# A graph kernel's adjacency matrix: edges sorted in two unequal pieces, each scattered to a matrix of its own, and added panel by panel in the first round

## What was changed

The edges are split: the first 32768 (two 128-wide blocks on 128 partitions, 8 levels, 120 compare steps, 16 turns) and the other 67232 (106 partitions by 640, 10 levels, 153 steps, 20 turns). There are two matrices in DRAM, both zeroed at the start. The first piece is sorted as before and scattered by 256 indirect DMAs to the first matrix. The second piece is sorted after it; there VectorE makes the masks itself (`ALU.is_gt`, into SBUF) and GpSimd has no part in it. Its 526 scatters go to the second matrix. The `join` is gone.

In round 0 SP loads each panel from both matrices, `rounds_sum` on VectorE adds them, and SP writes the sum back to the first matrix (`keep`), from which rounds 1 to 4 load. The second panel buffers overlay memory of the lists, so `EARLY` goes from 5 to 3, and `listed_at` places levels 4 to 8 in round 1 and 9, 10 and the final step in round 2.

```diff
+PIECES = ((128, 2, 8), (106, 5, 10))
+FIRST_EDGES = 128 * 2 * 128
 def edges_scalar(c, m, loaded, s, PS):
...
+        if not m.second:
+            edges_masks(c, m, s, PS, kind, block, where, n)
 def edges_order(v, m, s, PS, plan, i):
...
     ins.then_inc(s["keys"].sem, 1)
+    if m.second:
+        masks, _ = like(m.D[n % NK], old)
+        if n >= NK:
+            v.wait_ge(*s["swapped"](n - NK + 1))
+        for (a, b), k in zip(old, masks):
+            ins = v.tensor_tensor(k, a, b, ALU.is_gt)
+        ins.then_inc(s["mask"].sem, 1)
...
+NCELLS = (FIRST_EDGES // 128, (E - FIRST_EDGES + 127) // 128)
...
-EARLY = 5
+EARLY = 3
...
 def listed_at(l, q):
-    if q < 5:
-        level = EARLY + 1 + 5 * l + q
+    if l and q < 5:
+        level = EARLY + 1 + 5 * (l - 1) + q
         return level if level <= LAST_LEVEL + 1 else None
...
 def rounds_sync(q, a, m, s, hd, ADS, lm, li, SEGD, du, ce, regs):
...
+    def more(i):
+        r = i // 5
+        if i % 5 == 0:
+            q.wait_ge(ce["scattered0"].sem, regs[r])
+            q.wait_ge(ce["scattered1"].sem, regs[NG + r])
+        src, dst = sides(of_second, m.more[i % 2], i)
+        q.dma_start(dst, src).then_inc(s[f"more{i % 2}"].sem, 16)
+    def keep(i):
+        dst, src = sides(of_first, m.pan[i % NPAN], i)
+        q.dma_start(dst, src).then_inc(s[f"stored{i % NPAN}"].sem, 16)
...
+    for n in range(2):
+        q.wait_ge(*ce[f"first{n}"](LANDED[0][n]))
     for i in range(NPAN):
         panel(i)
+    q.wait_ge(*li["turned"](1))
+    q.wait_ge(*s["ht"](NB))
+    q.wait_ge(*s["brz"](1))
+    for i in range(2):
+        more(i)
     for i in range(NPANELS):
+        if i < FIRST_PANELS:
+            q.wait_ge(*s["summed"](i + 1))
+            keep(i)
...
         if i + NPAN < NPANELS:
             q.wait_ge(*s["panel_used"](i + 1))
+            if i < FIRST_PANELS:
+                q.wait_ge(*s[f"stored{i % NPAN}"](16 * (i // NPAN + 1)))
             panel(i + NPAN)
+        if i + 2 < FIRST_PANELS:
+            more(i + 2)
...
+def rounds_sum(v, m, s, q):
+    n = cols_of(q)
+    for i in range(5 * q, 5 * q + 5):
+        pan, more = m.pan[i % NPAN][:, :, 0:n], m.more[i % 2][:, :, 0:n]
+        v.wait_ge(*s[f"panel{i % NPAN}"](16 * (i // NPAN + 1)))
+        v.wait_ge(*s[f"more{i % 2}"](16 * (i // 2 + 1)))
+        v.tensor_tensor(pan, pan, more, ALU.add).then_inc(s["summed"].sem, 1)
...
+        for k, (ed, cm, SF, aidx) in enumerate(zip(eds, cms, SFS, AIDX)):
...
+            if k == 0:
+                edges_gpsimd(g, ed, es)
...
-        join([ce["cells"](2), ce["sf"](2), hd["zeroed"](16 * NZEROED)])
-        cells_gpsimd(g, SF, aidx, ce, AD)
+            g.wait_ge(*hd[f"zeroed{k}"](16 * NZEROED))
+            cells_gpsimd(g, ed, SF, aidx, ce, sc, ADS[k], "scattered" if k else "first", NCELLS[k])
```

More of the change, by code:

```diff
@@ L153, in network @@
             yield "T", "plain", 1 << i
-    for level in range(1, 11):
+    for level in range(1, levels + 1):
         yield "toN", level, 0
@@ L161, in network, with steps_of @@
             yield "T", "plain", 1 << i
-NSORT = 153
-NTURN = 20
+def steps_of(levels):
+    return 28 + sum(level + 7 for level in range(1, levels + 1)), 2 * levels
+NSORT, NTURN = steps_of(10)
 def halves(x, n, kind, block):
@@ L286, in edges_gpsimd @@
 def edges_gpsimd(g, m, s):
-    for i, (where, kind, block, n, turns, buf) in enumerate(weights_plan()):
+    for i, (where, kind, block, n, turns, buf) in enumerate(weights_plan(m)):
         if where in ("toN", "toT"):
@@ L317, in edges_tensor, with edges_masks, edges_scalar @@
         ins.then_inc(s["wt"].sem, 1)
-def edges_scalar(c, m, hd, s, PS):
-    c.wait_ge(*hd["edges"](48))
-    for where, kind, block, n, turns, buf in weights_plan():
+def edges_masks(c, m, s, PS, kind, block, where, n):
+    P, C = sized(m, where)
+    pairs, _ = halves(m.K[0][0:P], C, kind, block)
+    _, d = like(m.D[n % 2], pairs)
+    _, mask = like(PS[:, 4 + n % NMASK, :], pairs)
+    c.wait_ge(*s["diff"](n + 1))
+    if n >= NMASK:
+        c.wait_ge(*s["swapped"](n - NMASK + 1))
+    c.activation(mask, d, ACT.Relu).then_inc(s["mask"].sem, 1)
+def edges_scalar(c, m, loaded, s, PS):
+    c.wait_ge(*loaded)
+    for where, kind, block, n, turns, buf in weights_plan(m):
         if where in ("toN", "toT"):
@@ L372, in edges_swap @@
     new, _ = halves(m.W[where][1 - buf][0:P], C, kind, block)
-    masks, mask = like(PS[:, 4 + n % NMASK, :].bitcast(I32), old)
+    masks, mask = like((m.D[n % NK] if m.second else PS[:, 4 + n % NMASK, :]).bitcast(I32), old)
     v.wait_ge(*s["mask"](n + 1))
@@ L573, in due_tensor @@
     t.wait_ge(*s["held"](NG))
-    t.matmul(PS[:, 4, 0:NG], lhsT=cn.ones[0:112, :], rhs=m.held[0:112, :], start=True,
+    A, _, _ = PIECES[1]
+    t.matmul(PS[:, 4, 0:NG], lhsT=cn.ones[0:A, :], rhs=m.held[0:A, :], start=True,
              stop=True).then_inc(s["held_ps"].sem, 1)
@@ L1000, in rounds_gather @@
         i = (l * NG + q) * 5 + k
-        t.wait_ge(*s[f"panel{i % NPAN}"](16 * (i // NPAN + 1)))
+        if l:
+            t.wait_ge(*s[f"panel{i % NPAN}"](16 * (i // NPAN + 1)))
+        else:
+            t.wait_ge(*s["summed"](i + 1))
         if k == 0 and l * NG + q:
@@ L2693, in fresh, with twice @@
         return self.ctx.enter_context(self.nc.semaphore(f"{name}_{self.made}"))
+    def twice(self, counts, first, before):
+        if first is None:
+            return {name: Signal(self.fresh(name), 0) for name in counts}
+        return {name: Signal(first[name].sem, before[name]) for name in counts}
     def stage(self, counts, indirect=(), keep=()):
@@ L2767, in program @@
         lm = lists_memory(ar)
+        r.more.append(lm.room)
         late_top = ar.top
@@ L2806, in program @@
+        for n in range(2):
+            q.wait_ge(*hd[f"zeroed{n}"](16 * NZEROED))
         ro = sg.stage(dict.fromkeys(ROUNDS.split()))
```

330 lines of the change are left out of this document (182 added, 148 removed).

## The computation

```python
# inputs: src random, dst sorted ascending, dst = 3125 * u**2 (low nodes have many edges)
h = layernorm(x)
for i in range(5):
    m = h @ weight[i]
    msgs = m[src] * edge_weight[:, None]
    agg = segment_sum(msgs, dst, num_segments=3125)
    h = gru_cell(agg, h, w_ih, w_hh, b_ih, b_hh)   # r, z, n gates of a GRU
x = x + h
```

## The kernel as it stood

| | before |
|---|---|
| median of 3 runs | 5964.26 us (5962.94 to 5968.28) |
| profiled execution | 5959.86 us |
| its span, first to last instruction | 5958.5 us |
| TensorE busy | 4237.1 us (71%) |
| VectorE busy | 2620.9 us (44%) |
| ScalarE busy | 1804.9 us (30%) |
| GpSimd busy | 2385.9 us (40%) |
| mean granted TensorE clock | 0.848 of full |

### Profiler output for the unedited kernel

How to read it: one execution, slowest core, us unless ns; L and a number is a source line. 1 busy time by engine, 2 the same in 40 slices (tenths; PEclk the granted TensorE clock), 3 DMA queues, 4 the chain that set the end, 5 groups by cost and what they waited for, 6 DMA issues and landing times. The chain is left out here.

```text
span 5958.5 us, 61125 instructions
## 1 busy us (share of the span) xinstructions
PE 4237.1 (71%) x17122; PEld 2595.6 (44%) x17122; DVE 2620.9 (44%) x5608; ACT 1804.9 (30%) x3935; POOL 2385.9 (40%) x2863
## 2 busy tenths in 40 slices
PE   0111103458899999999999779577777767996793
PEld 0110101224445544545545356366666654664462
DVE  8888600224422222222223223655555568776435
ACT  4551000000101100101000321466666657995121
POOL 3336777777000000000000002577777755884124
PEclk8555556779999999999999888788889988997797
DMA  8001001121232232222322223477787764777123
GB/s 339 0 0 46 1 1 44 45 76 58 86 119 93 78 109 103 97 106 74 119 97 86 100 98 112 133 241 241 236 241 237 237 205 151 244 241 240 58 63 110
DMA packets 357160, 739.31 MB, mean 124 GB/s; under 512 B 78784, under 2 KB 178786, under 8 KB 337129
## 3 DMA queue, kind: packets, MB, share of 16 engines
q1 hardware_dynamic: 226361, 560.38, 26.9%
q0 software_dynamic: 76816, 147.75, 9.6%
q10 hardware_dynamic: 53664, 27.26, 1.6%
HBM read 537.00 MB, written 198.20 MB: 123 GB/s over the span
## 5 line engine op out<-in xcount | busy, mean ns | idle before, releaser
L1010 PE MATMUL PS<-mem 128*128 128x512 f32 (+1 forms) x3500 | 1364.2, 551 | 454.1 <-DMA mem<-adjacency 451.2
L1010 PEld LDWEIGHTS PS<-mem 128*128 128x128 f32 x3500 | 626.7, 191 | 1170.8 <-issue 717.3
L1859 POOL DMA_INDIRECT mem<-gat_rows,mem x832 | 816.1, 981 | 258.4 <-issue 232.0
L521 POOL DMA_INDIRECT adjacency<-mem x782 | 772.6, 988 | 281.4 <-issue 250.8
L1172 POOL TENSOR_TENSOR mem<-mem 128x256 f32<-128x256 f32 x25 | 17.5, 736 | 1769.5 <-DMA mem<-x 1769.5
L1118 DVE COPY mem<-PS 128x512 f32<-128x512 f32 (+1 forms) x35 | 21.8, 624 | 1319.5 <-PE PS L1010 1319.5
L1076 ACT ACTIVATE mem<-PS 128x512 f32<-128x512 f32 (+1 forms) x35 | 19.0, 543 | 1794.2 <-PE PS L1010 1794.2
L249 PE MATMUL PS<-mem 112*128 112x112 f32 (+3 forms) x462 | 101.7, 390 | 543.7 <-DVE mem L362 274.8
L2207 PE MATMUL PS<-mem 128*128 128x264 f32 x1660 | 461.8, 406 | 7.6 <-DVE mem L2164 5.8
L1902 PE MATMUL PS<-mem 128*128 128x256 bf16 x2496 | 388.6, 295 | 103.4 <-issue 103.2
L1940 ACT ACTIVATE mem<-PS,mem 128x256 f32<-128x256 f32 x832 | 424.7, 561 | 13.8
(11 more groups left out here) (392 smaller groups left out, 6762.3 us busy)
## 6 DMA issues: line engine op xcount, KB each, us to landing
mem<-adjacency SPq DMA_DIRECT2D x150, 1280.0 KB, 5.4
gathered_rows<-mem SPq DMA_DIRECT2D x416, 264.0 KB
mem<-gathered_rows SPq DMA_DIRECT2D x208, 528.0 KB, 4.6
adjacency<-mem SPq DMA_DIRECT2D x56, 800.0 KB, 20.8
mem<-edge_slots ACTq DMA_DIRECT2D x26, 1024.0 KB
mem<-w SPq DMA_DIRECT2D x32, 512.0 KB
mem<-gat_rows,mem POOLq DMA_INDIRECT x832
hidden_rows<-mem SPq DMA_DIRECT2D x25, 512.0 KB, 3.1
```

The costliest lines, as they stand in the source:

```text
L521: g.indirect_dma_start(AD[:, :], bass.IndirectOffsetOnAxis(ap=aidx[:, k:k + 1], axis=0), SF[:, k:k + 1], None).then_inc(s[f"scattered{n % ...
L1010: ins = t.matmul(PS[:, f, 0:n], lhsT=h[:, b, f * 128:(f + 1) * 128], rhs=m.pan[i % NPAN][:, j, 0:n], start=(b == 0), stop=(b == NB - 1))
L1859: g.indirect_dma_start(m.Dg[i % RING][:, k, j, :], None, HD[:, :], bass.IndirectOffsetOnAxis(ap=L.idxD[:, c:c + 1], axis=0)).then_inc(s[f" ...
```

## Measured

The edit saved 1.4% of the run time.

| | before | after |
|---|---|---|
| median of four runs | 5963.60 us (5961.78 to 5968.28) | 5882.16 us (5874.47 to 5891.75) |
| profiled execution | 5959.86 us | 5874.47 us |
| its span | 5958.5 us | 5873.1 us |
| mean granted TensorE clock | 0.848 | 0.894 |

The ratio after/before is 0.9863 (95% interval 0.9846 to 0.988): 81 us faster by the medians, 85.4 by the two profiled spans. The forecast gain was 130 us, the time 5834 us.

The account below looks back on a forecast made before the run. TensorE bounds rounds 1 to 4; before them come one sort, one scatter train and round 0's tail. Gain 210 - 29 - 51 = 130 us off 5959.86 gives 5830, as a median 5834; range 5765 to 5905.

Parts of the forecast that it names:

- First sort: Sort of the first piece: 120 steps of 1.07 us, turns of 3.3; ends at 197, first scatter at 209 us.
- Second sort: Sort of the second piece: VectorE sets a step of 2.0 us; 396 us in all with turns, prologue and cells.
- Rival B: The second sort is no cheaper, the second train starts at 673: gain 62 us, time 5902; chance 0.13.
- First train: The first 256 scatters, beside the second sort: 1.37 us each, 351 us, through at 560; 45 us of slack.
- Rival A: The sort starves the first scatters, 624 us for 256: 98 us slower, 6062; chance 0.06.
- Start of the second train: When the second piece's scatters begin: 605 us, bounds 550 and 665, with GpSimd long idle by then.
- Second train: Scatters to panel group 5's gate: 520 at 1.309 us, gate at 1289 instead of 1498.8; gain 210 us, bounds 178 and 230.
- Tail: Round 0 from group 5's gate to round 1: 145 us for 116, panels 13 apart; 29 lost, bounds 10 and 50.
- Levels: List levels moved into full rounds 1 and 2: 7.2 us each, seven more make 51 lost; bounds 13 and 70.
- Rival D: The moved list levels hide and the sorts' turns are cheap: gain 184 us, time 5780; chance 0.15.
- Rival C: TensorE's clock falls between round 0's panels, 17 us a panel: 40 us lost, time 5874; chance 0.10.
- The warning: VectorE holding the shared port keeps GpSimd from writing descriptors: 256 scatters take 794 us and the kernel gets slower.

Follow-up runs that it names:

- masks_psum: The changed kernel with the second sort's masks written to PSUM and read from there by the conditional copies: 5840.88 us, ratio 0.9791.
- no_cond: The changed kernel with the second sort's conditional copies left out, so the second piece's weights stay unsorted: 5821.37 us.
- small_add: The changed kernel with each sum of two panels cut to 8 of each 512 columns, all three transfers kept: 5834.19 us.
- small_both: The changed kernel with masks in PSUM and additions in five, plus round 0's later second-matrix loads and the store cut to eight columns: 5778.42 us.
- levels_moved: The kernel before with only the lists' levels moved as in the change (one matrix, old sort): 6001.74 us.

## Review

### Why the prediction was right in sign and short in size

**The chain** held: one sort, one train after the other, the tail, then full rounds. The gain of 130 us came out as 85.4 by the spans. It misses by 44.6: 25.7 at gate 5, 10.8 in the tail, 2.7 in the levels, 5.4 after round 4's start, whose cause is open. The 25.7 is what is left of larger errors with opposite signs: both sorts together were 73 us shorter than forecast, and the two trains lost 53 and 45 us that the sum didn't have. That the time came out inside the range is in part this luck. Two of the three signs of being wrong that the prediction named came up: the first train outlasted the second sort, and VectorE kept TensorE waiting wherever round 1 has a level (five of its seven groups). The third didn't: a conditional copy takes 0.75 us with its mask in SBUF and in PSUM alike.

**First sort.** Predicted to end with a first scatter at 209, measured 171.75. Too long, mainly by the turns: the conditional copies start 1.00 us apart for 1.07, and from the first of them at 13.5 to the last one's end at 159.2 that leaves some 1.6 us for each of 16 turns, not 3.3.

**Second sort.** The step was right, 2.01 us for 2.0. In all, from first scatter to second addresses, it took 360.6 us, not 396. Rival B, no cheaper sort, is out.

**First train.** This is the step that failed. "I add nothing: 45 us of slack follow" took the 1.37 us of a scatter beside compares; it was 1.616, and 413 us in place of 351. At 1.37 it would have been through at 523, ahead of the sort at 532.4. Rival A had this mechanism, with its point of decision at 1.55 us a scatter, and it came true in small: the train outlasts the sort by 53 us. It didn't turn the sign, because a scatter of the train took 1.616 us in the mean and not 2.44, and because both sorts were shorter than forecast. Its chance of 0.06 counted only the full price. A mild form belonged into the forecast's own range: the pace of the first train stood nowhere among the four terms that were varied. masks_psum and no_cond showed the cause after 280 us, the conditional copy with its mask in SBUF, and masks_psum gave back 33 us at this point.

**Start of the second train.** 585.6 for 605, better by 19: sorts 73 us shorter than forecast, less the 53. The lists, which wait for the sort on VectorE, ended with it at 707.8, not 783, so group 0's margin of 12 us was never tested.

**Second train.** 1.40 us a scatter for 1.309: 45 us over the 520. The working named the additions for VectorE's and TensorE's time only; what they do to GpSimd was not asked. small_add gave the old pace back with all transfers in place, so it isn't the panel loads. That is the largest term of the miss, and 1.37 us as the upper bound of the pace was too low. Gate 5 came 184 us earlier, inside the 178 to 230 given for it, only since the train started 19 us ahead of the forecast.

**Tail.** 155.7 us from the gate for 145 (29 lost forecast, 39.8 measured). In groups 1 to 4 the sums came 12.7 to 14.7 us apart, mostly 13, for 13. The miss is in the ends: the first matmul 9.9 us after the gate for 8.2, one gap of 14.6 us, group 6 at 24.4 for 20. small_both shows that the transfers are the larger part of the tail's loss. Another order of SP's queue wasn't tried.

**Levels.** 53.7 us for 51: the five in round 1 cost 39.2, 7.8 each for the 7.2 forecast, and levels_moved put 50.8 on rounds 1 and 2 with nothing else changed. Rival D, that they hide, is out; it would hold in round 0.

**Rival C**, the clock. TensorE was granted 0.67 from 700 to 872 us and 0.90 from 1324 to 1413; its gathers of a panel took 8.75 to 11.9 us, under the 13 between panels. It never set the pace.

**The warning** that the prediction took from the Trainium skill, "SBUF — State Buffer", § A bandwidth-pool intuition that's wrong (but worth ruling out), came true in part. The scatters that an addition held took 2.42 to 3.52 us, about the 3100 ns told there, but about half of those that met one weren't held, and the first train's 256 were busy for 333 us, not 794. The prediction took the small cost of a compare in the trace of before, 0.14 us, for that of all operations with inputs in SBUF. Conditional copies of 0.75 us and additions of 2.83 us, of which that trace has no example beside a scatter, cost more.

### What to carry to other kernels

When GpSimd issues descriptors beside VectorE, VectorE's instructions have to be read by their length and by where their inputs lie, not by VectorE's busy share: a mask in PSUM in place of SBUF, and long sums cut in pieces, gave some 65 us here at the same work (5882.16 to 5814.36 us, ratio 0.9863 to 0.9759). Pauses count as well: the longest holds, 7.25 and 19.79 us, lasted as long as VectorE's operations followed each other without one. The trace of before shows the price of the operations it contains; a new kind of operation beside a resource that is on the path needs a bound of its own in the range. And work for a bound engine is to be moved into the gaps where that engine waits, up to the point where it gets into the way of the thing it waits for: three levels were nearly free, two more made the kernel 35 us slower.

### What the runs showed of the hardware

- A scatter (an indirect DMA issued by GpSimd) that starts 0.14 us or more into a VectorE addition of 2560 columns with both inputs in SBUF ends 0.83 us after that addition (20 of 20 in after, 2.42 to 3.52 us for 0.957). One that starts before it, with nothing else on VectorE that holds it, isn't touched (0.95 to 0.97 in 21 of 21). Beside five additions of 512 columns in a row no scatter took more than 1.50 us, but one was held for 7.25 us over ten.
- With one input in PSUM the same additions cost it nothing (no scatter over 1.79 us, 1.313 us from one to the next).
- Compares of 265 to 320 columns with both inputs in SBUF cost a scatter 0.14 us in the mean (1.100 us with no conditional copies, from 280 to 420 us); with conditional copies among them whose mask lies in SBUF the mean is 1.41. Why that copy, of 0.75 us, holds a scatter for 3.17, over three compares and the next copy, and additions of 0.69 us mostly don't, stays open.
- A held scatter isn't always let in at the next operation's end. Four of the longest (3.17, 3.62, 7.25 and 19.79 us) lasted over several operations and ended 0.79 to 0.83 us after the last one's end; behind each of them VectorE paused, for 0.12 us at the least. Zeroing ran beside the 19.79 (401 GB/s from 200 to 240 us), but also beside after's first train at 381 GB/s, where no scatter ahead of 280 us took more than 2.65. It is an idea, not shown, that the spread of after's runs (5874 to 5892 us) has to do with such holds; they would start the second train late.
